# Splitting the expert weights without a scaling pass, with the casts on ScalarE and the differences on VectorE

## Chip, cores and metric

One core of one Trainium2 chip. The metric is the device time of one execution in microseconds (us), the median of several runs. Engine names are those of the profile: PE is TensorE, DVE is VectorE, ACT is ScalarE, POOL is GpSimd, SP is SyncE, which issues DMAs.

## What is computed

A cross-attention layer and a mixture-of-experts layer over 64 batches of 128 tokens of width 128, with 16 heads and 8 experts, all inputs and outputs in fp32.

```
x = x + xattn(layernorm(x), ctx_1024, ctx_1024, bias, Wq, Wk, Wv, Wp)   # x (64,128,128), ctx (64,120,128)
x = x + ffn(layernorm(x), gate_w, w_gate, w_up, w_down)
# ffn: affinity = softmax(x @ gate_w.T); each expert takes its top 32 tokens of a batch
h = silu(x_in @ w_gate) * (x_in @ w_up); out[idx] += gating * (h @ w_down)
```

The change touches neither the mathematics nor the experts' part. It touches how the weights `w_gate`, `w_up`, `w_down` are prepared while the attention runs.

## The kernel before

The kernel has two parts, one after the other: `attention`, up to about 750 us in the profile, and `experts` after it.

Products are taken in fp16 in two halves: each fp32 operand is split into an upper half (its fp16 rounding, `_hi`) and a lower half (the fp16 rounding of what is left, `_lo`), and three fp16 products are summed. Every split is a cast followed by a subtraction, on whichever engines the program names.

`attention` runs a software pipeline of slots `t`, one batch each. A slot has four steps `g`, one for each group of four heads. In slot `t` the scores, softmax and split of the probabilities are those of batch `t-1`, the Q, K, V products those of batch `t`, the normalisation of `x` that of batch `t+1`, and the product with V and the output projection lag by four and eight steps. Slots from `t` = 5 on are a loop of two slots in each round. Each engine has its own queue in program order, and semaphores tie them; nothing reorders work.

The queues around the change, for a slot `t`:

- **DVE**, step 0: statistics of `x` (L464), scores to `neg` and its minimum (L472, four heads), `bn_aggr` into `mv` (L488), reciprocal of the row sums (L509), `v_lo` (L514), `o_sb` (L522), lower half of the probabilities of the step before (L542). Step 1: L472, normalised `xn` of batch `t+1` (L494), L509, L514, L522, normalised `xn2` of batch `t-4` (L536), L542. Step 2: L472, L509, L514, L522, L542. Step 3: L472, residual sum (L499), L509, L514, L522, statistics (L529), L542.
- **POOL**: four times the pair "upper half of the probabilities" (`upper_parts`, L287) and "lower half of o" (`lower_o`, L295). Between them stand the epsilon (L306) and the power -0.5 (L312) for the normalisation, the split of the context (L319, L332), the split of `xn` (L339, L341), the split of `xn2` into `xg_hi` and `xg_lo` (L353, L361), and for one slice of 192 columns of the expert weights in a slot: scaling by 16 into `wsc` (L326), upper half `ffn_hi` (L348), lower half `ffn_lo` (L358).
- **ACT**, each step: `v_hi` (L405), `qk` (L411), upper half of o (L419), four exponentials (L443); in step 3 also L428 and L433, in step 0 L436.
- **SP**, each slot: four DMA transposes of the split probabilities and o (L247), one for each step. The transpose of step `g` waits for L542 of that step's probabilities, which DVE runs at the end of step `g+1`. After the first of them in a slot come the loads of `x` (L212) and of the context (L216) for batch `t+2`; after the second comes the load of the next weight slice into `wst` (L226). L464 of the next slot waits for the `x` and context loads.
- **PE**, each step: scores (L590), V product, output projection (L617 to L619) and product with V (L633 to L635), both of which wait for a transpose, then Q and K products (L575 to L577).

`wst` has two buffers; the load of a slice waits for `ffnw_ready` of the slice two before. `alone(engine)` is a no-op that carries a wait by itself.

Of the kernel before, what the change touches and what calls it, by code (L numbers as in the profile page):

```python
# [12 lines left out]
EPS = 1e-5  # L13
# [60 lines left out]
def attention(nc, v):  # L74
# [8 lines left out]
    with ExitStack() as ctx:  # L83
# [22 lines left out]
        wsc = sb("wsc", [D, WCH], F32)  # L106
# [42 lines left out]
        ctx_ready, ffnw_ready = sem("ctx_ready"), sem("ffnw_ready")  # L149
        pool_chain = sem("pool_chain")  # L150
# [21 lines left out]
        def live(b):  # L172

            return not isinstance(b, int) or 0 <= b < B
# [87 lines left out]
        def _(pool):  # L262
# [35 lines left out]
            def slot(t, par):  # L298
                c = chain(t)
                at = slice(t * WCH, (t + 1) * WCH) if isinstance(t, int) else bass.ds(t * WCH, WCH)  # L300
# [3 lines left out]
                pool.wait_ge(stats_ready, t + 2)  # L304
                alone(pool)
                pool.tensor_scalar(vpe[:, :], mv[:, :, 1], EPS, None, ALU.add).then_inc(pool_chain, 1)  # L306
                pool.wait_ge(pool_chain, c[0])
                if some(upto(t + 1)):
                    pool.wait_ge(xn_ready, upto(t + 1))
                if some(t - 4):  # L310
                    pool.wait_ge(xn2_ready, t - 4)
                pool.tensor_tensor(rstd[:, :], vpe[:, :], half[:, :], ALU.pow).then_inc(rstd_ready, 1)  # L312
# [7 lines left out]
                if live(t):  # L320

                    if some(t):
                        pool.wait_ge(ffnw_ready, t)
                    pool.wait_ge(loaded_ffn, (t + 1) * 16)
                    alone(pool)
                    pool.tensor_scalar(wsc[:, :], wst[par][:, :], WSCALE, None, ALU.mult).then_inc(pool_chain, 1)  # L326
                upper_parts(t, 0)
                lower_o(t, 1)
                if live(t + 1):

                    pool.wait_ge(pool_chain, c[1])
                    pool.tensor_tensor(ctx_lo[i][:, :], ctx_f[i][:, :], ctx_hi[i][:, :],  # L332
                                       ALU.subtract).then_inc(ctx_ready, 1)

                    pool.wait_ge(xn_ready, t + 2)
                    if some(t + 1):
                        pool.wait_ge(xT_written, t + 1)
                    alone(pool)
                    pool.tensor_copy(xn_hi[:, :], xn[:, :]).then_inc(pool_chain, 1)  # L339
                    pool.wait_ge(pool_chain, c[3])  # L340
                    pool.tensor_tensor(xn_lo[:, :], xn[:, :], xn_hi[:, :], ALU.subtract).then_inc(xn_parts_ready, 1)  # L341
                upper_parts(t, 1)
                lower_o(t, 2)
                if live(t):

                    pool.wait_ge(pool_chain, c[2])
                    alone(pool)
                    pool.tensor_copy(ffn_hi[:, at], wsc[:, :]).then_inc(pool_chain, 1)  # L348
                if live(t - 4):

                    pool.wait_ge(xn2_ready, t - 3)
                    alone(pool)
                    pool.tensor_copy(xg_hi[:, t - 4, :], xn2[:, :]).then_inc(pool_chain, 1)  # L353
                upper_parts(t, 2)
                lower_o(t, 3)
                if live(t):
                    pool.wait_ge(pool_chain, c[4])
                    pool.tensor_tensor(ffn_lo[:, at], wsc[:, :], ffn_hi[:, at], ALU.subtract).then_inc(ffnw_ready, 1)  # L358
                if live(t - 4):
                    pool.wait_ge(pool_chain, c[5])  # L360
                    pool.tensor_tensor(xg_lo[:, t - 4, :], xn2[:, :], xg_hi[:, t - 4, :],  # L361
                                       ALU.subtract).then_inc(xg_ready, 1)
                upper_parts(t, 3)

            def chain(t):

                def before(lag, each):
                    return each * (t - lag) if not isinstance(t, int) else each * min(max(t - lag, 0), B)  # L370
                c = 1 + (t + 1) + before(-1, 2) + before(0, 2) + before(4, 1)
                out = [c + 1]
                for batch in (t + 1, t, t + 1, t, t - 4):
                    out.append(out[-1] + (1 if live(batch) else 0))
                return out
# [4 lines left out]
        def _(act):  # L380
# [10 lines left out]
            def step(t, par, g):  # L391
# [42 lines left out]
                if gw == GROUPS - 1 and live(tw - 4):  # L434
                    act.wait_ge(logits_written, tw - 3)
                    nc.scalar.copy(logits[:, tw - 4, :], gate_out).then_inc(logits_ready, 1)  # L436
                if live(t - 1):

                    act.wait_ge(neg_ready, n + 1)
                    if some(n - 1):  # L440
                        act.wait_ge(p_lo_ready, n - 1)
                    for i in range(GH):
                        e = nc.scalar.activation(probs[g % 2][:, i, :], neg[g % 2][:, i, :], ACT.Exp,  # L443
                                                 bias=negmax[g % 2][:, i:i + 1], scale=-1.0)
                    e.then_inc(probs_ready, 1)
# [5 lines left out]
        def _(dve):  # L451
            dve.wait_ge(const_ready, 11)

            def step(t, par, g):
# [55 lines left out]
                if live(tw):  # L510
# [5 lines left out]
                                            v_hi[pw][0:K, at, 0:DH], ALU.subtract).then_inc(v_lo_ready, 1)  # L516
                if live(b4):
# [12 lines left out]
                if g == 1 and live(t - 4):  # L530
# [3 lines left out]
                    if some(t - 4):  # L534
                        dve.wait_ge(xg_ready, t - 4)
                    nc.vector.tensor_scalar(xn2[:, :], x_sb[:, t - 4, :], mv[:, 1, 0:1], rstd[:, 1:2],  # L536
                                            ALU.subtract, ALU.mult).then_inc(xn2_ready, 1)
                b1, g1 = behind(t, g, 1)
# [747 lines left out]
```

## Time and profile before

| | us |
|---|---|
| median of 3 runs | 1086.35 (1084.44 to 1086.76) |
| the profiled execution | 1088.91 |
| its span (first to last instruction) | 1086.8 |

| engine | busy us | share of the span |
|---|---|---|
| PE | 1003.1 | 92% |
| DVE | 900.8 | 83% |
| POOL | 881.3 | 81% |
| ACT | 811.6 | 75% |

The page's 40 slices show DVE, POOL and PE at 8 to 9 tenths in each slice up to the 27th, and the DMA engines at 8; after that, in the experts' part, DVE and POOL are at 4 to 7 and DMA at 1 to 2. The granted TensorE clock is full in all slices of the attention part. A row of the stretches view gives the stretch, its length, the busy us and instructions of PE, of PE's weight loads, of DVE, ACT and POOL, the granted clock, the DMA engines' share and GB/s. A row of the timeline reads: start, duration, engine, line, operation, output and inputs, and, where the engine was idle just before, for how long and who ended it. Two records of one engine that follow each other overlap by some 0.08 us on DVE and 0.04 us on POOL, so what an instruction costs its queue is the distance of the starts.

### The profile page before, as it was taken

The page shows a single profiled execution, that of the slowest core. Times are in us where ns is not written, and L with a number is a line of the kernel's source. Part 1 is how long each engine was busy: PE and PEld are TensorE (multiplying, and loading weights), DVE is VectorE, ACT ScalarE, POOL GpSimd, SP SyncE. Part 2 cuts the span into 40 slices and gives each one's busy share as a digit, 9 for nine tenths or more (in the row PEclk, how much of TensorE's full clock was granted, in tenths as well). Part 3 has the DMA queues.
Part 4 walks back from the last instruction along what each step waited for, and adds up shares of the span by engine and source line. Part 5 has one row for each costly group of instructions (what it writes and reads, how often), then busy time and mean ns, then how long its engine had stood idle before and what let it go on. Part 6 is the DMA issues. An engine that isn't in the chain of part 4 may idle for free. (4 is left out here: it accounts for less than half of the span.)

```text
span 1086.8 us, 47397 instructions
## 1 busy us (share of the span) xinstructions
PE 1003.1 (92%) x13640; PEld 810.8 (75%) x13640; DVE 900.8 (83%) x3848; ACT 811.6 (75%) x2408; POOL 881.3 (81%) x1411
## 2 busy tenths in 40 slices
PE   4889999999999999999999999984799999999995
PEld 3777888888888888888888888873366666666664
DVE  4999999999999999999999999994756565665553
ACT  5887888888888888888888888871476667566562
POOL 7789999999999999999999999983077767677673
PEclk9999999999999999999999999995599999999998
DMA  3998887888888887888888888882001121111112
GB/s 101 161 152 157 162 167 154 169 160 163 162 159 163 165 164 154 166 160 162 161 160 162 164 167 158 170 153 49 1 21 29 30 67 30 39 55 32 50 49 68
DMA packets 440585, 130.91 MB, mean 120 GB/s; under 512 B 417504, under 2 KB 433888, under 8 KB 440544
## 3 DMA queue, kind: packets, MB, share of 16 engines
q1 hardware_dynamic: 439680, 128.24, 60.7%
q10 hardware_dynamic: 864, 2.16, 0.6%
q8 instruction: 21, 0.34, 0.1%
q14 instruction: 20, 0.16, 0.1%
HBM read 16.58 MB, written 4.19 MB: 19 GB/s over the span
## 5 line engine op out<-in xcount | busy, mean ns | idle before, releaser
L443 ACT ACTIVATE probs<-neg,negmax 128x120 f32<-128x120 f32 x1024 | 320.8, 386 | 109.0 <-DVE negmax L472 108.7
L472 DVE CUSTOM_DVE_ANT_0 neg<-bk_s,bias_sb 128x120 f32<-128x120 f32 x1024 | 225.9, 274 | 3.1 <-PE bk_s L590 2.3
L1133 POOL TENSOR_TENSOR hid<-hid_f,hid 128x512 f16<-128x512 f32 x128 | 167.7, 1313 | 74.9 <-ACT hid L1087 73.9
L542 DVE TENSOR_TENSOR parts<-probs,parts 128x480 f16<-128x480 f32 x256 | 210.8, 824 | 3.1 <-POOL parts L287 2.4
L590 PE MATMUL bk_s<-qk 64*128 64x120 f32 x2048 | 181.4, 295 | 12.5 <-DVE negmax L472 7.2
L295 POOL TENSOR_TENSOR parts<-o_sb,parts 128x256 f16<-128x256 f32 x256 | 172.1, 672 | 9.0 <-ACT parts L419 5.5
L590 PEld LDWEIGHTS bk_s<-qk 64*128 64x128 f32 x2048 | 136.2, 186 | 35.7 <-issue 18.1
L1187 DVE TENSOR_TENSOR hid_f<-bk_u,silu 128x512 f32<-128x512 f32 x128 | 88.3, 691 | 85.9 <-ACT silu L1080 35.0
L287 POOL CAST parts<-probs 128x480 f16<-128x480 f32 x256 | 150.5, 588 | 9.9 <-ACT probs L443 6.1
L411 ACT COPY qk<-bk_a 128x496 f32<-128x496 f32 x256 | 145.9, 570 | 2.3 <-PE bk_a L577 2.3
L633 PE MATMUL bk_o<-v_hi,w_f 120*128 120x65 f16 x1024 | 121.4, 196 | 0.6 <-DMA w_f<-parts 0.4
L635 PE MATMUL bk_o<-v_hi,w_f 120*128 120x65 f16 x1024 | 120.8, 193 | 0.0
L634 PE MATMUL bk_o<-v_lo,w_f 120*128 120x64 f16 x1024 | 120.3, 192 | 0.0
L575 PE MATMUL bk_a<-xT,w_hi 128*128 128x128 f16 x512 | 113.8, 222 | 5.2 <-ACT qk L411 2.6
L617 PE MATMUL bk_y<-wp_hi,w_f 128*128 128x128 f16 x512 | 101.5, 223 | 16.4 <-DMA w_f<-parts 14.6
L577 PE MATMUL bk_a<-xT,w_hi 128*128 128x128 f16 x512 | 112.3, 219 | 0.0
L576 PE MATMUL bk_a<-xT,w_lo 128*128 128x128 f16 x512 | 112.2, 219 | 0.0
L419 ACT CAST parts<-o_sb 128x256 f16<-128x256 f32 x256 | 105.2, 411 | 8.6 <-DVE o_sb L522 8.6
L1080 ACT ACTIVATE silu<-bk_g 128x512 f32<-128x512 f32 x128 | 78.1, 610 | 44.6 <-PE bk_g L970 43.3
L576 PE MATMUL bk_a<-ctx_hi,w_lo 128*128 128x120 f16 x512 | 111.0, 217 | 0.0
L577 PE MATMUL bk_a<-ctx_lo,w_hi 128*128 128x120 f16 x512 | 111.0, 217 | 0.0
L575 PE MATMUL bk_a<-ctx_hi,w_hi 128*128 128x120 f16 x512 | 110.9, 217 | 0.0
(166 smaller groups left out, 3591.3 us busy)
## 6 DMA issues: line engine op xcount, KB each, us to landing
y_all<-y SPq DMA_DIRECT2D x128, 64.0 KB, 2.0
wst<-ffn_w SPq DMA_DIRECT2D x64, 96.0 KB, 2.5
w_f<-parts SPq DMA_TRANSPOSE x260, 3.8
x_sb<-x SPq DMA_DIRECT2D x64, 64.0 KB, 2.3
out<-x_sb SPq DMA_DIRECT2D x16, 256.0 KB, 2.0
ctx_f<-ctx_t SPq DMA_DIRECT2D x64, 60.0 KB, 2.0
w_f<-wqkv_t ACTq DMA_DIRECT2D x3, 512.0 KB, 5.5
wp_sb<-wp_t ACTq DMA_DIRECT2D x1, 512.0 KB, 5.9
```

The costliest lines, as they stand in the source:

```text
L287: pool.tensor_copy(p_parts[g][:, 0, :, 0:K], probs[g % 2][:, :, :]).then_inc(p_hi_ready, 1)
L295: pool.tensor_tensor(o_parts[g5][:, 1, :, :], o_sb[g5 % 2][:, :, :], o_parts[g5][:, 0, :, :], ALU.subtract).then_inc(o_lo_ready, 1)
L411: nc.scalar.copy(qk[pw][:, gw, :], bk_a[:, 0:QK]).then_inc(qk_ready, 1)
L443: e = nc.scalar.activation(probs[g % 2][:, i, :], neg[g % 2][:, i, :], ACT.Exp, bias=negmax[g % 2][:, i:i + 1], scale=-1.0)
L472: r = nc.vector.tensor_tensor_reduce(out=neg[g % 2][:, i, :], in0=bk_s[i % 2][:, (i // 2) * K:(i // 2 + 1) * K], in1=bias_sb[:, :], scale= ...
L542: nc.vector.tensor_tensor(p_parts[g1][:, 1, :, 0:K], probs[g1 % 2][:, :, :], p_parts[g1][:, 0, :, 0:K], ALU.subtract).then_inc(p_lo_ready, 1)
L575: nc.tensor.matmul(out, lh, rh, start=True, stop=False)
L576: nc.tensor.matmul(out, ll, rh, start=False, stop=False)
L577: return nc.tensor.matmul(out, lh, rl, start=False, stop=True)
L590: m = nc.tensor.matmul(bk_s[h][:, j * K:(j + 1) * K], qk[p1][r, g, j * S:(j + 1) * S], qk[p1][r, g, GP * S + j * K:GP * S + (j + 1) * K], ...
L633: nc.tensor.matmul(bk_o[:, i * OW:(i + 1) * OW], ph, v_hi[p2][0:K, h, :], start=True, stop=False)
L1133: nc.gpsimd.tensor_tensor(hid[1][par][:, ic, :], hid_f[ic % 2][:, :], hid[0][par][:, ic, :], ALU.subtract).then_inc(hid_lo_ready, 1)
```

## The change

The scaling pass over a weight slice is gone, and its buffer `wsc` with it. ACT casts the slice with the scale 16 straight from `wst` to `ffn_hi` in step 1, ahead of the exponentials, and casts `xn2` to `xg_hi` in step 2, also ahead of them. DVE forms `ffn_lo` = 16 `wst` - `ffn_hi` in one instruction in step 2, ahead of L542, and adds the epsilon (`vpe`) in step 0, between L514 and L522. POOL keeps the power, the subtraction for `xg_lo`, and the rest. Three semaphores tie the new hand-overs.

```diff
@@ gpsimd, slot
-                pool.wait_ge(stats_ready, t + 2)
+                pool.wait_ge(vpe_ready, t + 2)
                 alone(pool)
-                pool.tensor_scalar(vpe[:, :], mv[:, :, 1], EPS, None, ALU.add).then_inc(pool_chain, 1)
-                pool.wait_ge(pool_chain, c[0])
                 if some(upto(t + 1)):
                     pool.wait_ge(xn_ready, upto(t + 1))
                 if some(t - 4):
                     pool.wait_ge(xn2_ready, t - 4)
+                alone(pool)
                 pool.tensor_tensor(rstd[:, :], vpe[:, :], half[:, :], ALU.pow).then_inc(rstd_ready, 1)
...
-                if live(t):
-
-                    if some(t):
-                        pool.wait_ge(ffnw_ready, t)
-                    pool.wait_ge(loaded_ffn, (t + 1) * 16)
-                    alone(pool)
-                    pool.tensor_scalar(wsc[:, :], wst[par][:, :], WSCALE, None, ALU.mult).then_inc(pool_chain, 1)
                 upper_parts(t, 0)
...
-                if live(t):
-
-                    pool.wait_ge(pool_chain, c[2])
-                    alone(pool)
-                    pool.tensor_copy(ffn_hi[:, at], wsc[:, :]).then_inc(pool_chain, 1)
-                if live(t - 4):
-
-                    pool.wait_ge(xn2_ready, t - 3)
-                    alone(pool)
-                    pool.tensor_copy(xg_hi[:, t - 4, :], xn2[:, :]).then_inc(pool_chain, 1)
...
-                if live(t):
-                    pool.wait_ge(pool_chain, c[4])
-                    pool.tensor_tensor(ffn_lo[:, at], wsc[:, :], ffn_hi[:, at], ALU.subtract).then_inc(ffnw_ready, 1)
                 if live(t - 4):
-                    pool.wait_ge(pool_chain, c[5])
+
+                    pool.wait_ge(xg_hi_ready, t - 3)
+                    alone(pool)
@@ scalar, step, ahead of the exponentials
+                if g == 1 and live(t):
+
+                    at = slice(t * WCH, (t + 1) * WCH) if isinstance(t, int) else bass.ds(t * WCH, WCH)
+                    act.wait_ge(loaded_ffn, (t + 1) * 16)
+                    alone(act)
+                    nc.scalar.activation(ffn_hi[:, at], wst[par][:, :], ACT.Copy, scale=WSCALE).then_inc(ffn_hi_ready, 1)
+                if g == 2 and live(t - 4):
+
+                    act.wait_ge(xn2_ready, t - 3)
+                    alone(act)
+                    nc.scalar.copy(xg_hi[:, t - 4, :], xn2[:, :]).then_inc(xg_hi_ready, 1)
@@ vector, step, between v_lo and o_sb
+                if g == 0:
+
+                    dve.wait_ge(stats_ready, t + 2)
+                    if some(t + 1):
+                        dve.wait_ge(rstd_ready, t + 1)
+                    alone(dve)
+                    nc.vector.tensor_scalar(vpe[:, :], mv[:, :, 1], EPS, None, ALU.add).then_inc(vpe_ready, 1)
@@ vector, step, ahead of L542
+                if g == 2 and live(t):
+
+                    at = slice(t * WCH, (t + 1) * WCH) if isinstance(t, int) else bass.ds(t * WCH, WCH)
+                    dve.wait_ge(ffn_hi_ready, t + 1)
+                    alone(dve)
+                    nc.vector.scalar_tensor_tensor(out=ffn_lo[:, at], in0=wst[par][:, :], scalar=WSCALE, in1=ffn_hi[:, at],
+                                                   op0=ALU.mult, op1=ALU.subtract).then_inc(ffnw_ready, 1)
```

## Rows read from the trace of the kernel before

**Rows 1.** Stretch 100 to 660 us of the attention part: busy time by engine.

```profile
100.00:660.00 560.00, 543.92 (x8526) 478.06 (x8524) 546.52 (x2778) 477.16 (x1565) 522.49 (x959) 1.00 0.84 162
```

**Rows 2.** Timeline of DVE in one slot: start, duration, line, idle time before.

```profile
301.04 0.29 DVE L464 BATCH_NORM_STATS2 stats<-x_sb 128x6 f32 x1 [0.37 <-DMA ctx_f<-ctx_t]
...
302.09 0.24 DVE L488 BATCH_NORM_AGGREGATE mv<-stats 128x2 f32<-128x6 f32 x2
...
302.63 0.41 DVE L522 TENSOR_TENSOR o_sb<-bk_o,rsum 128x256 f32<-128x256 f32 x1
302.96 0.65 DVE L542 TENSOR_TENSOR parts<-probs,parts 128x480 f16<-128x480 f32 x1
...
304.33 0.46 DVE L494 TENSOR_SCALAR xn<-x_sb,mv,rstd 128x128 f32 x1
304.59 0.20 DVE L509 RECIPROCAL rsum<-bk_o 128x4 f32<-128x4 f32 x1
...
305.32 0.75 DVE L536 TENSOR_SCALAR xn<-x_sb,mv,rstd 128x128 f32 x1
306.00 0.88 DVE L542 TENSOR_TENSOR parts<-probs,parts 128x480 f16<-128x480 f32 x1
306.80 0.27 DVE L472 CUSTOM_DVE_ANT_0 neg<-bk_s,bias_sb 128x120 f32<-128x120 f32 x1
...
308.35 0.87 DVE L542 TENSOR_TENSOR parts<-probs,parts 128x480 f16<-128x480 f32 x1
...
311.08 0.77 DVE L542 TENSOR_TENSOR parts<-probs,parts 128x480 f16<-128x480 f32 x1
312.00 0.29 DVE L464 BATCH_NORM_STATS2 stats<-x_sb 128x6 f32 x1 [0.16 <-issue]
```

**Rows 3.** Timeline of SP's DMA issues in the same slot.

```profile
307.18 1.43 SPq L247 DMA_TRANSPOSE w_f<-parts  x1
...
309.78 0.33 SPq L216 DMA_DIRECT2D ctx_f<-ctx_t  x1
```

**Rows 4.** Lines L464 and L216, 100 to 660 us: durations, first and last start, landing.

```profile
L464 DVE BATCH_NORM_STATS2 stats<-x_sb x51: 280/294/297, 101.7 to 656.7; 128x6 f32 x51
...
DMA to landing us min/median/max: 1.8/2.0/2.2
```

**Rows 5.** Timeline of POOL in the same slot.

```profile
302.49 0.22 POOL L306 TENSOR_SCALAR vpe<-mv 128x2 f32<-128x2 f32 x1 [0.29 <-DVE mv L488]
302.80 0.72 POOL L312 TENSOR_TENSOR rstd<-vpe,half 128x2 f32<-128x2 f32 x1
...
304.00 0.72 POOL L326 TENSOR_SCALAR wsc<-wst 128x192 f32<-128x192 f32 x1 [0.24 <-DMA wst<-ffn_w]
...
305.32 0.67 POOL L295 TENSOR_TENSOR parts<-o_sb,parts 128x256 f16<-128x256 f32 x1
305.95 0.41 POOL L332 TENSOR_TENSOR ctx_lo<-ctx_f,ctx_hi 128x120 f16<-128x120 f32 x1
306.31 0.72 POOL L339 CAST xn_hi<-xn 128x128 f16<-128x128 f32 x1
...
308.64 0.78 POOL L348 CAST ffn_hi<-wsc 128x192 f32 x1
...
310.78 0.55 POOL L358 TENSOR_TENSOR ffn_lo<-wsc,ffn_hi 128x192 f32 x1
```

**Rows 6.** Timeline of ACT in the same slot.

```profile
304.16 0.41 ACT L419 CAST parts<-o_sb 128x256 f16<-128x256 f32 x1
304.47 1.26 ACT L443 ACTIVATE probs<-neg,negmax 128x120 f32<-128x120 f32 x4
...
307.72 1.25 ACT L443 ACTIVATE probs<-neg,negmax 128x120 f32<-128x120 f32 x4 [0.97 <-DVE negmax L472]
```

**Rows 7.** Line L546: the same DVE instruction as the new one, on 1024 columns.

```profile
L546 DVE SCALAR_TENSOR_TENSOR wp_lo<-wp_sb,wp_hi x1: 1215/1215/1215, 22.9 to 22.9; 128x1024 f16<-128x1024 f32 x1
```

**Rows 8.** Timeline of PE: the projection that waits for a transpose.

```profile
306.42 0.23 PE L617 MATMUL bk_y<-wp_hi,w_f 128*128 128x128 f16 x1 [0.17 <-DMA w_f<-parts]
```

More of the change, by code:

```diff
@@ L105, in attention @@
         wst = two("wst", [D, WCH], F32)
-        wsc = sb("wsc", [D, WCH], F32)
         stats = sb("stats", [S, 2, 6], F32)
@@ L149, in attention @@
         ctx_ready, ffnw_ready = sem("ctx_ready"), sem("ffnw_ready")
+        ffn_hi_ready, xg_hi_ready = sem("ffn_hi_ready"), sem("xg_hi_ready")
+        vpe_ready = sem("vpe_ready")
         pool_chain = sem("pool_chain")
@@ L299, in slot @@
                 c = chain(t)
-                at = slice(t * WCH, (t + 1) * WCH) if isinstance(t, int) else bass.ds(t * WCH, WCH)
                 i = (par + 1) % 2
                 lower_o(t, 0)
-                pool.wait_ge(stats_ready, t + 2)
+                pool.wait_ge(vpe_ready, t + 2)
                 alone(pool)
-                pool.tensor_scalar(vpe[:, :], mv[:, :, 1], EPS, None, ALU.add).then_inc(pool_chain, 1)
-                pool.wait_ge(pool_chain, c[0])
                 if some(upto(t + 1)):
@@ L329, in slot @@
                 if live(t + 1):
-                    pool.wait_ge(pool_chain, c[1])
+                    pool.wait_ge(pool_chain, c[0])
+                    alone(pool)
                     pool.tensor_tensor(ctx_lo[i][:, :], ctx_f[i][:, :], ctx_hi[i][:, :],
@@ L339, in slot @@
                     pool.tensor_copy(xn_hi[:, :], xn[:, :]).then_inc(pool_chain, 1)
-                    pool.wait_ge(pool_chain, c[3])
+                    pool.wait_ge(pool_chain, c[1])
+                    alone(pool)
                     pool.tensor_tensor(xn_lo[:, :], xn[:, :], xn_hi[:, :], ALU.subtract).then_inc(xn_parts_ready, 1)
@@ L343, in slot @@
                 lower_o(t, 2)
-                if live(t):
-                    pool.wait_ge(pool_chain, c[2])
-                    alone(pool)
-                    pool.tensor_copy(ffn_hi[:, at], wsc[:, :]).then_inc(pool_chain, 1)
-                if live(t - 4):
-                    pool.wait_ge(xn2_ready, t - 3)
-                    alone(pool)
-                    pool.tensor_copy(xg_hi[:, t - 4, :], xn2[:, :]).then_inc(pool_chain, 1)
                 upper_parts(t, 2)
                 lower_o(t, 3)
-                if live(t):
-                    pool.wait_ge(pool_chain, c[4])
-                    pool.tensor_tensor(ffn_lo[:, at], wsc[:, :], ffn_hi[:, at], ALU.subtract).then_inc(ffnw_ready, 1)
                 if live(t - 4):
-                    pool.wait_ge(pool_chain, c[5])
+                    pool.wait_ge(xg_hi_ready, t - 3)
+                    alone(pool)
                     pool.tensor_tensor(xg_lo[:, t - 4, :], xn2[:, :], xg_hi[:, t - 4, :],
@@ L365, in chain @@
             def chain(t):
[L369 to L375, printed above, removed]
+                hi = 2 * (t + 1) if not isinstance(t, int) else 2 * min(t + 1, B)
+                return [1 + hi + (k if live(t + 1) else 0) for k in (1, 2)]
             slots(pool, slot)
```

## Prediction, made before the changed kernel was run

> **What bounds the kernel now.** I read the slices of the page first: only the attention part (to about 750 us) contains what the change edits, so the experts' part is carried over as it is. Then the stretches [rows 1]: over 560 us DVE is busy 546.5, PE 543.9, POOL 522.5, ACT 477.2, and the DMA engines 84%. DVE is the fullest queue, and the change adds to it; a reader would stop here and forecast a slowdown. The timeline of one slot [rows 2] says more. DVE's only idle time in the slot stands before L464, and what ends it is the context load. That closes a loop:
>
> - L464 starts at 301.04; the second L542 of the slot ends at 306.88, 5.84 later [rows 2];
> - that end frees SP, which issues the transpose at 307.18 and, behind it, the two loads, the context at 309.78: 2.90 after 306.88 [rows 3];
> - the context lands 2.0 after its issue [rows 4], at 311.78, and L464 follows at 312.00, 0.22 later [rows 2].
>
> Sum 5.84 + 2.90 + 2.0 + 0.22 = 10.96, the slot. The mean slot is (656.7 - 101.7) / 50 = 11.10 [rows 4]. So a slot has two halves of different worth. The first half, L464 to the second L542 (steps 0 and 1 of DVE), is in the loop and counts fully. The second half (steps 2 and 3) runs beside SP and the loads, which take 5.12 from 306.88. The next L472 starts at 306.80, and the slot's last L542 ends at 311.85, so L464 could start at 311.77 [rows 2], the records overlapping by 0.08: DVE needs 4.97 and the loads let it go 0.23 later.
>
> **What stretches DVE.** L542 takes 0.65, 0.88, 0.87, 0.77 in the four steps [rows 2], for the same 480 columns. 
>
> **The change part by part, for the first half.**
> - *Epsilon on DVE*: two columns. The nearest row is L488, two such small instructions in 0.24, so 0.08 to 0.12 each. Bounds 0.05 and 0.26 (L494); I take 0.08, all in the loop. Its waits are for L488, two instructions older, and for the last power, long done.
> - *Power on POOL*: before, L306 starts 0.16 after `mv` is written (302.33 to 302.49) and L312 at 302.80 [rows 5]. New: the epsilon starts at 302.63 in L522's old place, ends near 302.77, and POOL starts 0.16 to 0.25 later, 302.93 to 303.02, against L542 at 303.04. If the power goes first, it ends at 303.7; if L542 does, the power waits for it to 303.60 and ends near 304.3. Its reader L494 now stands at 304.41, so neither costs DVE.
> - *Scaling pass gone (L326)*: 0.72 and the 0.24 wait for `wst` in front of it. L295 of step 1, now at 305.32, then depends on L419 (ends 304.57 [rows 6]) or on POOL's queue: 304.65 with the early power, 305.0 with the late one (power to 304.25, then 0.20 for L319, the distance from L312's end to L326 less the wait, and 0.60 for L287, from L326's end to L295).
> - *What DVE meets*: late power: L295 at 305.0 still covers L536 (305.40), then the pattern of before, in which the next L472 comes 1.48 after L295's start (305.32 to 306.80 [rows 2, 5]): 306.48. Early power: L332 at 305.28 covers L536 to 305.68, L339 (0.29 alone) holds L542 to 305.95, and 305.95 + 0.56 = 306.51. Both give about 306.50 in place of 306.80: gain 0.30, net of the epsilon. In slots where `wst` lands later the pile-up is lighter already, so over all slots I take 0.24.
>
> **Second half.**
> - *`ffn_lo` on DVE*: L546 on 1024 columns takes 1.215 [rows 7], L542 on 480 takes 0.65 at its shortest [rows 2]; that is 1.04 ns a column, so 192 take 0.35 and cost the queue 0.27, 0.30 with its no-op. It reads two SBUF operands as L542 does, so POOL can hold it. It stands 1.55 after L472 (306.80 to 308.35), at 308.05, near L295 of step 2: wait 0 to 0.38.
> - *L348 and L358 gone from POOL*: 1.33 by their rows. L542 of step 2 meets an idle POOL (the next exponentials end near 308.7, 0.3 before their 308.97 [rows 6]): gain 0.22. L542 of step 3 meets `xg_lo` or nothing: 0 to 0.12, I take 0.
> - Sum: 4.97 + 0.30 - 0.22 = 5.05, up to 5.43. From 306.50 that ends at 311.55 to 311.93; the loads allow 306.58 + 5.12 = 311.70. So the loads stay the bound, or DVE passes them by 0.23 at most.
>
> **On the other queues, at nothing.** ACT: `ffn_hi` costs less than L419's 0.31 for 256 columns (304.16 to 304.47 [rows 6]); it delays the exponentials of step 1, and the idle 0.97 before those of step 2 swallows it and `xg_hi`. Its wait for `wst` has the exponentials queued behind it; the slice landed at 304.00 or before [rows 5], 0.5 before ACT asks. If that cover were gone, the wait would eat into the same 0.97. `ffn_hi` is ready some 3 us before DVE asks for it. SP: no issue moves; the `wst` load now waits for a DVE instruction of the slot before, done. PE: L617 waited 0.17 for a transpose at 306.42 [rows 8]; that transpose hangs on the same loop, so it keeps its distance to L464, while DVE's reader comes 0.3 earlier; what it may wait falls into the second half. Start and tail: the last normalisation loses a hand-over, under 0.5 once.
>
> **Sum.** A slot gains the smaller of the two: 0.24 if the loads bind, 0.30 - 0.23 = 0.07 if DVE's second half is held fully. I take 0.20, for the loads mostly. Of 64 slots 56 are full ones: 56 x 0.20 = 11.2 us. Against the profiled execution 1088.9 - 11.2 = 1077.7; the median of the runs is 2.5 below it, so 1075.
>
> **A rule against a row.** L312 ran from 302.80 to 303.52 and L542, which began in it at 302.96, took 0.65, its shortest [rows 2, 5]: this POOL instruction held nothing. The Trainium skill, "SBUF — State Buffer", section "SBUF: two separate sides", says that the port pair of the two engines is an exclusive lock which whoever starts first keeps for the whole instruction. By that rule L542 would have ended at 304.08, not 303.61. For the casts and subtractions above row and rule go the same way.
>
> **Rivals.**
> - *A, the power holds L542 of step 0.* It would then cost up to 303.7 - 303.04 = 0.66 a slot in the loop: -0.20 + 0.66 = +0.46, 56 times, 26 us: 1112. L312 beside L542 today speaks against it; that the power now starts closer to L542, for it. It is what the rule just cited would do.
> - *B, slower by the queue that is fullest.* The new instruction lands on the start of a 0.67 L295, and the first half keeps its 0.65 of losses because the delayed L295 moves with DVE. Then the first half is 5.84 + 0.08, the second 4.97 + 0.30 + 0.63 - 0.22 = 5.68, the slot 5.84 + 5.68 = 11.52 less overlap, +0.35 over the mean: +20 us, 1106. It decides when the second half passes 5.12 + 0.08 + what the first gains. Against: POOL loses 2.3 us a slot (L306, L326, L348, L358 [rows 5]) of 11.10 x 522.5 / 560 = 10.4 [rows 1], so it stands idle more.
> - *C, the loop keeps its length.* POOL's order re-forms, L536 and L542 lose 0.55 as before, the 0.08 is added and the second half is hidden: gain 0 to 0.1, 1081 to 1089.
> - *D, both halves get clear.* L295 ends before L536 and `xn_hi` is behind L542: first half 5.3, gain 0.4 to 0.5, 1058 to 1064.
> - *E, it doesn't do what it says:* a table switch on ACT for the scaled copy. L389 is a scaled copy too, and the trace has no table load between it and the exponentials; under 1 in 100.
>
> **How the numbers follow.** Forecast (gain 0.1 to 0.33, 1068 to 1081) 0.50; C 0.18; D 0.10; A 0.05; B 0.17. The range takes in the forecast, C, half of D and the milder B: 1064 to 1092. A measurement tells about 0.2%, 2.2 us, from no change: faster 0.50 + 0.10 + 0.08 of C = 0.68, same 0.10, slower 0.22.
>
> **What would show it.** L464 still ended by the context load, now 10.85 to 10.95 apart; the second L542 ending 5.5 to 5.6 after L464; L295 of step 1 at 4.0 or earlier after L464; L542 of step 2 at 0.65; the new instruction at 0.35, or up to 0.7 if held. Wrong if L542 of step 0 grows beyond 0.65, if L494 waits for the power, or if L464 starts with no idle before it and the slot is over 11.1.

## The result and the profile after

| | median us | runs |
|---|---|---|
| before | 1086.55 | 12 (1084.14 to 1089.13) |
| after | 1083.17 | 12 (1079.80 to 1084.69) |

The ratio after to before is 0.9962, with a 95% interval of 0.9952 to 0.9972: faster by 3.4 us. The direction was forecast, the size was not: 11 us were. The profiled execution has a span of 1080.4 us.

In the stretches view of the changed kernel POOL has lost its work, as meant (522.5 to 400.1 us), and ACT has taken some (477.2 to 501.3), beside [rows 1]:

```profile
100.00:660.00 560.00, 546.68 (x8574) 480.98 (x8572) 542.65 (x2893) 501.32 (x1674) 400.11 (x711) 1.00 0.85 163
```

The timeline of DVE in one slot answers to [rows 2]. L453 is the old L464, L461 the old L472, L483 the old L494 (`xn`), L532 the old L536 (`xn2`), L545 the old L542 (lower half of the probabilities):

```profile
299.78 0.30 DVE L453 BATCH_NORM_STATS2 stats<-x_sb 128x6 f32 x1 [0.41 <-DMA ctx_f<-ctx_t]
...
301.36 0.16 DVE L512 TENSOR_SCALAR vpe<-mv 128x2 f32<-128x2 f32 x1
301.43 0.42 DVE L518 TENSOR_TENSOR o_sb<-bk_o,rsum 128x256 f32<-128x256 f32 x1
301.76 0.65 DVE L545 TENSOR_TENSOR parts<-probs,parts 128x480 f16<-128x480 f32 x1
...
303.13 0.67 DVE L483 TENSOR_SCALAR xn<-x_sb,mv,rstd 128x128 f32 x1
303.72 0.17 DVE L498 RECIPROCAL rsum<-bk_o 128x4 f32<-128x4 f32 x1
...
304.45 0.36 DVE L532 TENSOR_SCALAR xn<-x_sb,mv,rstd 128x128 f32 x1
304.73 0.74 DVE L545 TENSOR_TENSOR parts<-probs,parts 128x480 f16<-128x480 f32 x1
305.39 0.27 DVE L461 CUSTOM_DVE_ANT_0 neg<-bk_s,bias_sb 128x120 f32<-128x120 f32 x1
...
306.94 0.34 DVE L539 SCALAR_TENSOR_TENSOR ffn_lo<-wst,ffn_hi 128x192 f32 x1
307.20 0.65 DVE L545 TENSOR_TENSOR parts<-probs,parts 128x480 f16<-128x480 f32 x1
...
309.71 0.64 DVE L545 TENSOR_TENSOR parts<-probs,parts 128x480 f16<-128x480 f32 x1
310.60 0.29 DVE L453 BATCH_NORM_STATS2 stats<-x_sb 128x6 f32 x1 [0.25 <-DMA ctx_f<-ctx_t]
```

Two things stand here. In the second half both L545 are at their shortest (0.65 and 0.64, against 0.87 and 0.77), and L539 takes 0.34: that half stays hidden, as forecast. In the first half L532 and L545 have also shrunk (0.36 and 0.74, against 0.75 and 0.88), but `xn` (L483) has grown from 0.46 to 0.67, and what it costs its queue from 0.26 to 0.59 (303.13 to 303.72). The loss has moved from one instruction to another. The timeline of POOL, beside [rows 5], says why:

```profile
301.75 1.21 POOL L311 TENSOR_TENSOR rstd<-vpe,half 128x2 f32<-128x2 f32 x1 [0.76 <-DVE vpe L512]
302.91 0.28 POOL L318 CAST ctx_hi<-ctx_f 128x120 f16<-128x120 f32 x1
303.13 0.59 POOL L288 CAST parts<-probs 128x480 f16<-128x480 f32 x1
303.68 0.67 POOL L296 TENSOR_TENSOR parts<-o_sb,parts 128x256 f16<-128x256 f32 x1
304.31 0.41 POOL L325 TENSOR_TENSOR ctx_lo<-ctx_f,ctx_hi 128x120 f16<-128x120 f32 x1
304.67 0.28 POOL L332 CAST xn_hi<-xn 128x128 f16<-128x128 f32 x1
```

The power (L311) starts at 301.75, 0.01 ahead of L545 of step 0 on DVE, and takes 1.21 where it took 0.72: it ends at 302.96, 0.55 after L545. POOL's queue behind it is late, and the cast of the probabilities (L288) starts at 303.13, exactly with `xn`, which ends 0.08 after it. This is no chance of one slot. By line, from 100 to 660 us (durations shortest, median, longest, then first and last start), for L453, L311 and L483:

```profile
L453 DVE BATCH_NORM_STATS2 stats<-x_sb x51: 294/295/299, 100.9 to 652.7; 128x6 f32 x51
...
L311 POOL TENSOR_TENSOR rstd<-vpe,half x51: 1089/1206/1210, 102.8 to 654.7; 128x2 f32<-128x2 f32 x51
...
L483 DVE TENSOR_SCALAR xn<-x_sb,mv,rstd x51: 661/666/669, 104.2 to 656.1; 128x128 f32 x51
```

The power is held in every slot, and `xn` takes 0.66 or more in every slot. The mean slot is (652.7 - 100.9) / 50 = 11.04, against 11.10 [rows 4]; 0.06 on 56 slots is 3.4 us, the whole of the result. Slot by slot in the timelines, over 50 slots, the first half (L464 to the end of the second L542) has a mean of 5.82 before and 5.80 after, the second half 5.06 and 4.91, and the idle time ahead of L464 0.22 and 0.33. Inside the first half the terms nearly cancel: against the kernel before, L545 of step 0 starts 0.14 later in the mean of these slots, `xn` is longer by 0.28, and `xn2` and the second L545 are shorter by 0.26 and 0.20.

Slots come in two kinds, the two of a round of the loop. The first half takes 5.69 in one and 5.91 in the other. Rows of L542 / L545 of step 0 in the other kind, and of what stands ahead of `o_sb` or in its old place, before (its slot starts at 312.00 [rows 2]) and after (its slot starts at 310.60):

```profile
313.70 0.41 DVE L522 TENSOR_TENSOR o_sb<-bk_o,rsum 128x256 f32<-128x256 f32 x1
314.03 0.65 DVE L542 TENSOR_TENSOR parts<-probs,parts 128x480 f16<-128x480 f32 x1
```
```profile
312.40 0.16 DVE L512 TENSOR_SCALAR vpe<-mv 128x2 f32<-128x2 f32 x1
...
312.80 0.65 DVE L545 TENSOR_TENSOR parts<-probs,parts 128x480 f16<-128x480 f32 x1
```

L542 starts 2.03 into the slot before, and L545 2.20 into it after, so with the epsilon this queue is 0.17 later here; in the kind shown above 1.98 against 1.92 [rows 2], 0.06. Of the 0.17, 0.10 are there when the epsilon starts: at 1.80 into the slot, where `o_sb` started at 1.70. No run explains these 0.10.

### The profile page after: what moved, and what is told of

Its sections match the earlier page's. It is cut to its first block and busy times, and to the rows that moved or that the text cites. A ratio compares the mean times of both kernels' runs of the same rounds, so it can differ in the third digit from the quotient of the medians.

```text
span 1080.4 us, 47391 instructions
## 1 busy us (share of the span) xinstructions
PE 1001.7 (93%) x13640; PEld 810.5 (75%) x13640; DVE 895.2 (83%) x3981; ACT 839.0 (78%) x2536; POOL 724.7 (67%) x1086
## 5 line engine op out<-in xcount | busy, mean ns | idle before, releaser
L461 DVE CUSTOM_DVE_ANT_0 neg<-bk_s,bias_sb 128x120 f32<-128x120 f32 x1024 | 226.2, 275 | 3.3 <-PE bk_s L593 2.2
L288 POOL CAST parts<-probs 128x480 f16<-128x480 f32 x256 | 151.9, 593 | 95.2 <-ACT probs L432 95.2
L296 POOL TENSOR_TENSOR parts<-o_sb,parts 128x256 f16<-128x256 f32 x256 | 172.0, 672 | 48.8 <-ACT parts L397 48.8
L545 DVE TENSOR_TENSOR parts<-probs,parts 128x480 f16<-128x480 f32 x256 | 171.3, 669 | 0.0
L311 POOL TENSOR_TENSOR rstd<-vpe,half 128x2 f32<-128x2 f32 x69 | 77.2, 1118 | 68.2 <-DVE vpe L512 68.2
L1090 ACT CAST hid<-hid_f 128x512 f16<-128x512 f32 x128 | 80.7, 630 | 39.5 <-DVE hid_f L1190 39.2
```

The costliest lines, as they stand in the source:

```text
L288: pool.tensor_copy(p_parts[g][:, 0, :, 0:K], probs[g % 2][:, :, :]).then_inc(p_hi_ready, 1)
L296: pool.tensor_tensor(o_parts[g5][:, 1, :, :], o_sb[g5 % 2][:, :, :], o_parts[g5][:, 0, :, :], ALU.subtract).then_inc(o_lo_ready, 1)
L461: r = nc.vector.tensor_tensor_reduce(out=neg[g % 2][:, i, :], in0=bk_s[i % 2][:, (i // 2) * K:(i // 2 + 1) * K], in1=bias_sb[:, :], scale= ...
L545: nc.vector.tensor_tensor(p_parts[g1][:, 1, :, 0:K], probs[g1 % 2][:, :, :], p_parts[g1][:, 0, :, 0:K], ALU.subtract).then_inc(p_lo_ready, 1)
```

## The experiments

Two questions were open: is the loop through SP and the context load real, and did the late power eat the gain. Each kernel was timed beside the kernel before on the same chip. The first four (`e1_eps_pool` to `e4_loads_first`) ran on another chip than the rest. There the kernel before took 1094.24 us, on the other 1087.5 to 1087.6, so ratios are compared, not times. The traces show where the 6.6 us come from: the context load takes 2.08 to 2.13 in the mean from issue to landing on the first chip, and 1.98 to 2.01 on the other, and 56 x 0.1 is some 6 us in a kernel whose slots wait for it. A kernel whose slots don't wait for it should not pay these 6 us, so its ratio on the first chip should come out too low by some 0.6%; that is worked out, not run. That bears on `e2_eps_only` and `e4_loads_first`; their slot lengths are the safer numbers.

**Epsilon back on GpSimd (`e1_eps_pool`).** The changed kernel, without the DVE instruction and with

```diff
-                pool.wait_ge(vpe_ready, t + 2)
+                pool.wait_ge(stats_ready, t + 2)
                 alone(pool)
+                pool.tensor_scalar(vpe[:, :], mv[:, :, 1], EPS, None, ALU.add).then_inc(vpe_ready, 1)
+                pool.wait_ge(vpe_ready, t + 2)
                 ...
                 alone(pool)
```

> The changed kernel with the epsilon alone put back on GpSimd, where it was. Theory 1 (late power): behind v_lo the epsilon makes the power start with L542 of step 0, wait for it (1.15 us instead of 0.72), and push GpSimd's cast of the probabilities of step 0 onto the start of DVE's xn, which then costs 0.33 more in the loop. With the epsilon back, the power takes 0.72 again, xn costs 0.26 of the queue, the first half of a slot is 5.35 to 5.50 us instead of 5.80, and the kernel takes 1062 to 1069 us. Theory 2 (the first half keeps its losses wherever GpSimd's work stands; only DVE's 0.07 to 0.17 us for the epsilon come back): first half 5.65 to 5.75, 1074 to 1080 us.

Measured: 1077.83 us, ratio 0.9854 (0.9835 to 0.9874). It is 1.1% better than the changed kernel's ratio; on the scale of the main result it is 0.9854 x 1086.55 = 1070.7 us, between what the two theories said. The trace holds both cases side by side. Timelines of DVE and POOL in one slot (starts at 318.69), then in the slot before it (starts at 307.02); L540 is the old L542, L485 `xn`, L313 the power, L288 the cast of the probabilities:

```profile
320.60 0.65 DVE L540 TENSOR_TENSOR parts<-probs,parts 128x480 f16<-128x480 f32 x1
...
321.97 0.34 DVE L485 TENSOR_SCALAR xn<-x_sb,mv,rstd 128x128 f32 x1
...
323.34 0.74 DVE L540 TENSOR_TENSOR parts<-probs,parts 128x480 f16<-128x480 f32 x1
```
```profile
320.53 0.72 POOL L313 TENSOR_TENSOR rstd<-vpe,half 128x2 f32<-128x2 f32 x1 [0.17 <-POOL vpe L306]
...
321.43 0.59 POOL L288 CAST parts<-probs 128x480 f16<-128x480 f32 x1
```
```profile
309.06 0.65 DVE L540 TENSOR_TENSOR parts<-probs,parts 128x480 f16<-128x480 f32 x1
...
310.43 0.70 DVE L485 TENSOR_SCALAR xn<-x_sb,mv,rstd 128x128 f32 x1
```
```profile
308.56 0.22 POOL L306 TENSOR_SCALAR vpe<-mv 128x2 f32<-128x2 f32 x1 [0.27 <-DVE mv L479]
309.08 1.20 POOL L313 TENSOR_TENSOR rstd<-vpe,half 128x2 f32<-128x2 f32 x1 [0.30 <-POOL vpe L306]
...
310.47 0.58 POOL L288 CAST parts<-probs 128x480 f16<-128x480 f32 x1
```

Where the power starts 0.07 ahead of L540 (320.53, 320.60), it takes 0.72, L288 runs while DVE is at the scores, and `xn` takes 0.34. Where it starts 0.02 behind (309.08, 309.06), it takes 1.20, L288 meets `xn`, and `xn` takes 0.70. The first half is 5.39 and 5.78. Theory 1 is right in one kind of slot; the other kind, in which POOL's queue reaches the power a little later, I had not counted with.

Why it is later there can be read beside the kernel before. The edit puts the epsilon back, but not all of POOL's old queue: the change had also put a no-op (`alone`) directly ahead of the power, and it is still there. The same kind of slot in the kernel before, which starts at 312.00:

```profile
313.54 0.22 POOL L306 TENSOR_SCALAR vpe<-mv 128x2 f32<-128x2 f32 x1 [0.16 <-DVE mv L488]
313.93 0.72 POOL L312 TENSOR_TENSOR rstd<-vpe,half 128x2 f32<-128x2 f32 x1 [0.17 <-POOL vpe L306]
```

The epsilon starts 1.54 into the slot in both kernels. The power follows 0.39 after it here and 0.52 after it in `e1_eps_pool` (0.31 and 0.40 in the other kind). So the no-op goes with 0.09 to 0.13 of lateness, and that is enough to put the power from 0.10 ahead of DVE's instruction to 0.02 behind it. No run takes out the no-op by itself.

**The epsilon alone (`e2_eps_only`).** The kernel before, with the epsilon on DVE behind `v_lo` as in the change, and with the change's no-op ahead of the power; nothing else is changed.

```diff
-                pool.wait_ge(stats_ready, t + 2)
+                pool.wait_ge(vpe_ready, t + 2)
                 alone(pool)
-                pool.tensor_scalar(vpe[:, :], mv[:, :, 1], EPS, None, ALU.add).then_inc(pool_chain, 1)
-                pool.wait_ge(pool_chain, c[0])
                 ...
+                alone(pool)
                 pool.tensor_tensor(rstd[:, :], vpe[:, :], half[:, :], ALU.pow).then_inc(rstd_ready, 1)
```

> The kernel before with the epsilon alone moved to DVE, behind v_lo. Both theories: the power takes about 1.15 us. Theory 1: GpSimd's scaling pass then meets xn instead of the cast, and L295 of step 1 starts about 4.7 after L464 instead of 4.3, behind L536; L542 meets it or slips ahead, first half 5.5 to 6.0, 1075 to 1092 us. Theory 2: only the epsilon's own 0.07 to 0.17 us are added, first half 5.9 to 6.0, 1091 to 1096 us.

Measured: 1110.30 us, ratio 1.0142 (1.0114 to 1.0170). Both expectations were too low: this part of the change alone makes the kernel 1.4% slower, and the slot goes from 11.10 to 11.46. POOL, then DVE (L543 is `xn2`, L549 the old L542; the slot starts at 300.00):

```profile
304.35 0.58 POOL L288 CAST parts<-probs 128x480 f16<-128x480 f32 x1
304.91 0.67 POOL L296 TENSOR_TENSOR parts<-o_sb,parts 128x256 f16<-128x256 f32 x1
```
```profile
304.38 0.63 DVE L543 TENSOR_SCALAR xn<-x_sb,mv,rstd 128x128 f32 x1
304.97 1.12 DVE L549 TENSOR_TENSOR parts<-probs,parts 128x480 f16<-128x480 f32 x1
```

With POOL's queue late, `xn2` begins 0.03 behind L288 and is held, and L549 begins 0.06 behind L296 and loses 0.47. What is new here is the second: `xn2` takes 0.63 in the mean of the slots, as before (0.62), while L549 of step 1 takes 1.12 and that of step 2 1.11, against 0.94 and 0.93. So the late power costs through the POOL instructions that it pushes onto instructions of DVE, and which these are depends on the rest of the two queues.

**Epsilon one instruction earlier (`e3_eps_early`).** The changed kernel with the DVE instruction behind the reciprocal (L498) in place of behind `v_lo`.

```diff
                     nc.vector.reciprocal(rsum[:, :], o[:, :, DH]).then_inc(rsum_ready, 1)
+                if g == 0:
+                    ...
+                    nc.vector.tensor_scalar(vpe[:, :], mv[:, :, 1], EPS, None, ALU.add).then_inc(vpe_ready, 1)
```

> The changed kernel with the epsilon on DVE but one instruction earlier, behind the reciprocal and ahead of v_lo (about 0.3 us earlier). Theory 1: the power starts 0.25 us ahead of L542, takes 0.72, and the cast of the probabilities is clear of xn: first half 5.45 to 5.60, 1066 to 1074 us. Theory 2: no change against the changed kernel beyond 2 us, 1081 to 1085 us.

Measured: 1133.30 us, ratio 1.0360 (1.0339 to 1.0381), far outside both. The power did as theory 1 said: 0.69 in all slots. But theory 1's conclusion, that an unheld power makes a short first half, is false as a rule. DVE, then POOL, in one slot (starts at 303.90):

```profile
307.57 0.77 DVE L483 TENSOR_SCALAR xn<-x_sb,mv,rstd 128x128 f32 x1
...
309.00 0.52 DVE L532 TENSOR_SCALAR xn<-x_sb,mv,rstd 128x128 f32 x1
309.44 1.03 DVE L545 TENSOR_TENSOR parts<-probs,parts 128x480 f16<-128x480 f32 x1
```
```profile
307.59 0.67 POOL L296 TENSOR_TENSOR parts<-o_sb,parts 128x256 f16<-128x256 f32 x1
...
309.01 0.43 POOL L335 TENSOR_TENSOR xn_lo<-xn,xn_hi 128x128 f16<-128x128 f32 x1
309.38 0.58 POOL L288 CAST parts<-probs 128x480 f16<-128x480 f32 x1
```

Three instructions of DVE now start within 0.06 of one of POOL and are all held: `xn` by L296, `xn2` by L335, L545 by L288. The first half is 6.54, 0.74 more than in the changed kernel; some 0.16 of it is not held time, since L545 of step 0 already starts that much later (2.25 against 2.09 into the slot, in the mean). The theory that stands after this run is wider: the first half is DVE's own work plus what the coincidences with POOL cost, and a shift of 0.05 to 0.2 in either queue sets which of them happen. The power held by L545 is the coincidence that the change made.

**Loads ahead of the transpose (`e4_loads_first`).** The changed kernel with one edit in SP's queue:

```diff
                 for g in range(GROUPS):
-                    turn(t, g)
                     if g == 0 and live(t + 2):
                         load_x(t + 2, par)
+                    turn(t, g)
```

> The changed kernel with SP issuing the loads of x and context ahead of the slot's first transpose. Theory of the loop (the slot is the first half plus the 5.24 us of SP and loads): L464 no longer waits for the context, the slot becomes the sum of DVE's two halves, 5.80 + 4.91 - 0.08 = 10.63 instead of 11.04, 1058 to 1066 us. Rival (DVE's wait at L464 only shows where some other engine is the bound, TensorE at 98 percent or the DMA engines at 85): the idle time moves to another place, 1078 to 1085 us.

Measured: 1056.30 us, ratio 0.9648 (0.9631 to 0.9665). The row of L453 gives a slot of (651.0 - 109.0) / 51 = 10.63, the number expected, and the list of what ended DVE's idle time has no entry for L453 any more:

```profile
L453 DVE BATCH_NORM_STATS2 stats<-x_sb x52: 278/281/286, 109.0 to 651.0; 128x6 f32 x52
```

The loop is real, and down to this slot length no other engine ends a wait of L453. By the slots the edit is worth 11.04 - 10.63 = 0.41, or 23 us; the ratio says more, for the reason given above.

**The loop, tried from the other side (`e9_double_lo`).** The changed kernel with the new instruction for `ffn_lo` issued twice, once into a spare buffer: additional work, not needed for the result.

```diff
                 ...
+                    nc.vector.scalar_tensor_tensor(out=spare[par][:, :], in0=wst[par][:, :], scalar=WSCALE, in1=ffn_hi[:, at],
+                                                   op0=ALU.mult, op1=ALU.subtract).then_inc(spare_ready, 1)
                     nc.vector.scalar_tensor_tensor(out=ffn_lo[:, at], in0=wst[par][:, :], scalar=WSCALE, in1=ffn_hi[:, at],
                                                    op0=ALU.mult, op1=ALU.subtract).then_inc(ffnw_ready, 1)
```

> The changed kernel with the new DVE instruction for the lower half of the weights issued twice, once into a spare buffer. Theory of the loop: the second half grows by 0.27 to 0.30 (4.91 to 5.20) and the 0.33 + 0.08 of idle time before L464 takes it: no more than 3 us, ratio 0.996 to 1.000. Rival (DVE's queue is the bound, each instruction costs its time): +0.28 x 57 = 16 us, ratio 1.011.

Measured: ratio 0.9969 (0.9959 to 0.9980), the changed kernel's own. The groups view has the two instructions at their full time, 17 us each over the stretch, and the slot is (653.9 - 100.9) / 50 = 11.06, against 11.04:

```profile
L545 DVE SCALAR_TENSOR_TENSOR ffn_lo<-wst,ffn_hi 128x192 f32 x50 | 17.3, 347 | 0.0
L543 DVE SCALAR_TENSOR_TENSOR spare<-wst,ffn_hi 128x192 f16<-128x192 f32 x50 | 17.2, 343 | 0.0
```

The idle time ahead of the statistics has shrunk from 0.33 to 0.11. An instruction of 0.34 in the second half of the fullest queue costs 0.02 a slot at most, as long as it fits into that idle time.

**Loads first in the kernel before (`e5_before_loads_first`).** The edit of `e4_loads_first`, made to the kernel before.

> The kernel before with the loads of x and context issued ahead of the slot's first transpose. Theory of the loop: the wait at L464 goes, the slot is DVE's 5.82 + 5.06 - 0.08 = 10.80 instead of 11.10, 17 us, ratio 0.984. Without the loop the change is worth its two halves, 10.80 - 10.65 = 0.15 a slot or 0.8 percent, twice what it was worth with it. Rival (the fullest engine is held elsewhere): ratio 0.995 or more.

Measured: 1074.15 us, ratio 0.9873 (0.9857 to 0.9890), somewhat less than forecast. The slot is (654.8 - 110.6) / 50 = 10.88, not 10.80. The power's row shows that the shift has made the same coincidence here:

```profile
L312 POOL TENSOR_TENSOR rstd<-vpe,half x52: 718/959/1214, 101.3 to 656.5; 128x2 f32<-128x2 f32 x52
```

It does so in every second slot: those with a power of 0.72 have a length of 10.60 in the mean, those with 1.21 one of 11.17. With the loop out of the way in both kernels the difference is 10.88 - 10.63 = 0.25 a slot, four times the 0.06 behind the loop. That is not a clean price of the change, since both kernels carry a held power in it, the changed one in all slots and this one in half of them.

**Two old waits moved (`e10_hoist`).** The changed kernel, no work moved: POOL's two waits on results of the slot before stand in front of the wait for the epsilon. One of the two no-ops goes with them to the front, and the other, which had carried the wait for the epsilon, is gone.

```diff
-                pool.wait_ge(vpe_ready, t + 2)
-                alone(pool)
                 if some(upto(t + 1)):
                     pool.wait_ge(xn_ready, upto(t + 1))
                 if some(t - 4):
                     pool.wait_ge(xn2_ready, t - 4)
                 alone(pool)
+                pool.wait_ge(vpe_ready, t + 2)
                 pool.tensor_tensor(rstd[:, :], vpe[:, :], half[:, :], ALU.pow).then_inc(rstd_ready, 1)
```

> The changed kernel with GpSimd's two old waits (normalised x and x1 of the slot before, long over) in front of the wait for the epsilon instead of behind it; no work is moved. Theory 1 (late power): the power starts about 0.1 earlier, at 1.85 to 1.9 after L464 in the slots in which L542 starts at 1.98, is no longer held (0.72 instead of 1.15) and xn is clear of the cast of the probabilities: first half 5.45 to 5.55 there, 5.9 where L542 comes later by sequencing if the power still meets it; ratio to the kernel before 0.975 to 0.985. Theory 2 (the place of the epsilon doesn't matter, the first half keeps its losses): 0.995 to 0.998, as the changed kernel.

Measured: 1065.72 us, ratio 0.9811 (0.9793 to 0.9829). Two waits that are long over and two no-ops stood between the epsilon and the power; without them the power starts 0.15 to 0.26 earlier, and the waits pass while POOL is idle. L452, L310 and L482 are L453, L311 and L483 of the changed kernel:

```profile
L452 DVE BATCH_NORM_STATS2 stats<-x_sb x53: 285/295/296, 100.4 to 658.5; 128x6 f32 x53
...
L310 POOL TENSOR_TENSOR rstd<-vpe,half x52: 688/688/690, 102.3 to 649.8; 128x2 f32<-128x2 f32 x52
...
L482 DVE TENSOR_SCALAR xn<-x_sb,mv,rstd x52: 340/343/346, 103.8 to 651.3; 128x128 f32 x52
```

The power is held in no slot (0.69), `xn` takes 0.34 in all of them, and the slot is (658.5 - 100.4) / 52 = 10.73. The first half is 5.39 and 5.55 in the two kinds. The first half has lost 5.80 - 5.47 = 0.33 in the mean, the amount by which `xn` had been held. This is the gain that the prediction had counted with and more, and all that the edit did was to undo the late power.

**The same with the epsilon on GpSimd (`e7_pool_hoist`).** The edits of `e1_eps_pool` and of `e10_hoist` together.

> The kernel with the epsilon back on GpSimd (first half 5.39 in the slots with the power at 0.72, 5.79 in those with it at 1.2) and in addition the two old waits in front. Theory 1: the power starts 0.1 to 0.2 earlier in both kinds of slot and is held in none: first half 5.35 to 5.45 everywhere, slot 10.65, ratio to the kernel before 0.966 to 0.972. Theory 2: as without the hoist, 0.985.

Measured: 1064.72 us, ratio 0.9794 (0.9777 to 0.9810). The power takes 0.72 in all slots and the first half is 5.43, as expected, but the ratio is outside the expected 0.966 to 0.972. That range did not follow from its own slot: 0.45 a slot are 25 us, a ratio of 0.977. The slot came to 10.71 rather than 10.65 (its second half grew from 4.91 to 5.05; 2.5 us over 52 slots, 0.05 a slot, are waits of DVE's reciprocal, half of them for PE's product with V, and the rest is not explained). Beside `e1_eps_pool` it is the other kind of slot that has recovered. Beside `e10_hoist` (0.9811) it puts DVE's own price for the epsilon at some 0.2%, and the intervals of the two ratios overlap.

**Control (`e12_before_hoist`).** The kernel before with the same waits in front, and one no-op more, which goes to the front with them.

> Control: the kernel before with the same two old waits of GpSimd moved in front of the wait for the statistics. Theory 1: in this kernel the power is held in no slot, and the scaling pass behind it waits for its DMA anyway, so an earlier power brings little: ratio 0.995 to 1.003. Rival (the moved waits save time by themselves, whatever the rest): ratio 0.985, as between the changed kernel and its hoisted form.

Measured: 1084.96 us, ratio 0.9976 (0.9961 to 0.9990). The moved waits are worth 0.2% where the power was not held, against 1.5% (0.9811 to 0.9962) where it was. From the epsilon's start to the power's now pass 0.31 in both kinds of slot, against 0.31 and 0.39: taking the waits away is worth 0 in one kind and 0.08 in the other.

**Both causes removed (`e11_hoist_loads`, `e8_pool_hoist_loads`).** `e10_hoist` with the SP edit of `e4_loads_first`, and `e7_pool_hoist` with it.

> The changed kernel with both edits: GpSimd's two old waits in front, and SP's loads ahead of the first transpose. If both causes add up, the slot is DVE's two halves, 5.47 + 4.91 to 5.03 - 0.08 = 10.30 to 10.42, against 10.65 with the loads alone: ratio 0.945 to 0.952, 1028 to 1036 us. Rival (TensorE or SP, both near 9.9 us a slot, or a transpose that lands late now end the wait): slot 10.55 to 10.65, ratio 0.960 to 0.965.

> The same two edits with the epsilon on GpSimd: first half 5.43, slot 10.25 to 10.40, ratio 0.943 to 0.952. Rival as above: 0.960 to 0.965.

Measured: 1037.81 us, ratio 0.9540 (0.9518 to 0.9562), and 1048.91 us, ratio 0.9639 (0.9616 to 0.9661). Both are above the expected ranges, the first by 0.002, the second by 0.012 (its ratio falls into the rival's range, but without the rival's sign: DVE has no idle time before its statistics there either). The first is the fastest version found, 4.6% under the kernel before and 4.2% under the changed one. Its slot and its stretches:

```profile
L452 DVE BATCH_NORM_STATS2 stats<-x_sb x55: 279/286/289, 99.8 to 656.8; 128x6 f32 x55
```
```profile
100.00:660.00 560.00, 558.52 (x9182) 512.19 (x9181) 559.92 (x3101) 536.72 (x1792) 408.81 (x761) 1.00 0.91 174
```

The slot is 10.31, DVE's two halves back to back (5.43 + 4.97 - 0.08 = 10.32), and DVE is busy in all of the 560 us. In the second version the power is held again in every second slot (1.23 in one kind, 0.72 in the other), and its slot is 10.45. So here the place of the epsilon on DVE is the better one, while in `e1_eps_pool` it was the worse.

## Why the prediction was right or wrong

- *The loop of SP, the loads and the first half:* right. `e4_loads_first` took it away and the slot fell to the sum of DVE's halves; `e9_double_lo` showed the second half to have room for one more such instruction.
- *Rule of the fullest queue:* rightly set aside. DVE's work grew and the kernel did not slow down.
- *Second half:* right in that it stays hidden; its own sum was off, without effect. `ffn_lo` took 0.34 for 0.35 and was not held. L542 of step 2 lost its 0.22 (0.28 in the mean of the slots), and L542 of step 3 its 0.12 as well, which I had put at 0. So the half went from 5.06 to 4.91, where I had it grow by 0.08.
- *Epsilon on DVE at 0.08:* 0.06 in one kind of slot and 0.17 in the other, so 0.115 in the mean of these rows; mis-sized by 0.035 a slot, 2 us in all. `e7_pool_hoist` and `e10_hoist`, which differ in the epsilon's place and its waits alone, give about the same: 0.07 and 0.16.
- *Power on POOL:* the late case came true, in all slots. The power started 1.97 after L453 (the old L464) in one kind, the latest time forecast (303.02 is 1.98 after L464), and 2.30 in the other, where DVE's queue is later too. The no-op that the change puts ahead of the power is part of it (0.09 to 0.13, `e1_eps_pool`), and the prediction had not named it. The step that failed is the sentence "so neither costs DVE". It looked only at the reader of the power, L494, and whether its operand would be there. It left out that POOL's cast (L287, now L288) moves with the power, and that it then starts with L494 and holds it for 0.33. I had put the two side by side in time myself (cast 0.60 ahead of an L295 at 305.0, L494 at 304.41) and had not drawn the conclusion, though it is what I had done for L536 and L542.
- *What DVE meets:* L295 of step 1 starts 3.90 after L464 (303.68), the forecast being 4.0 or earlier; in the other kind 4.12. (The 0.20 put down for L319 is 0.24 by the rows named, 303.52 to 304.00 less the wait of 0.24; it changes nothing here.) But with L494 pushed back by 0.33, L536 no longer meets it. The coincidences forecast there (by its working, about 0.3 for L536 and 0.2 for L542) came to about 0.02 and 0.09. The two errors partly cancel: the next L472 starts 5.61 after L464 in the slot shown and 5.83 in the other kind, against 5.46 forecast and 5.76 before. That the result is a small gain and not a loss is the luck of this cancelling.
- *Sum:* 0.20 a slot forecast, 0.06 measured; 11.2 us against 3.4. `e10_hoist`, in which the power is not held, has 0.37 a slot. The term that was wrong is the 0.24 for the first half, which came to 0.02.
- *Rivals:* A (the power holds L542) did not happen; L545 of step 0 is at 0.65. It was the other way round, L542 holds the power. B did not happen either: `ffn_lo` was not held and the second half shrank. (Its sum leaves out the 0.08 that it names; with it the slot would be 0.42 longer, not 0.35.) C (the loop keeps its length, the first half loses as before) is nearest to the outcome, by another route than the one I gave it. It had 0.18. D's gain of 0.4 to 0.5 is nearly what `e10_hoist` reached (0.37), with the power out of the way.
- *Signs of being wrong:* none of the three came. L542 of step 0 kept its 0.65, L494 did not wait for the power, and there is idle time ahead of L453. The failure showed in what was expected if right: slots 11.04 apart instead of 10.85 to 10.95, and the second L542 ending 5.69 and 5.91 after L464 instead of 5.5 to 5.6.

The rule of the Trainium skill ("SBUF — State Buffer", "SBUF: two separate sides"), that whoever starts first keeps the shared ports for the whole instruction, fits here in that the loser waits for the winner's end: `xn` for L288's, the power for L545's. Who wins is not given by the starts in the records. The power with 0.07 of a lead (320.53 and 320.60) ran its 0.72 beside an L540 of 0.65, so neither waited. With 0.01 of a lead (301.75 and 301.76) it was held. `xn` in `e1_eps_pool`, 0.04 ahead of L288 (310.43 and 310.47), was held too. The measurement decides. Nor does the rule fit L325 and L532: 304.31 to 304.72 covers the start of `xn2` at 304.45, which took 0.36. The prediction's case of an early power had counted on such a hold of L536 by L332; in `e10_hoist`, where the power is early, `xn2` takes 0.34 to 0.38. No run here explains these pairs.

## What to carry to other kernels

Ask first which wait closes the loop from one slot to the next; only the stretch of the fullest queue that lies in that loop counts, and the rest of it is free as long as idle time is left before the loop closes (0.33 a slot here). Where two engines hold each other up, work taken off one moves all that stands behind it, so lay the new timeline of both queues side by side and look at every pair that begins together, not only at the one whose operand has moved. Here a handover that came 0.15 to 0.26 us late ate most of what the change had saved. Old waits and no-ops belong in front of the one wait that is really waited for, and an experiment that puts one instruction back should put back its waits and no-ops as well, or they are tested with it.

## What was not expected of the hardware

- Waits that are long over and no-ops take time in POOL's queue: two of each, taken away from behind the epsilon, brought the power forward by 0.15 to 0.26 (start 1.97 and 2.30 after L453 in the two kinds, 1.82 and 2.04 in `e10_hoist`), and that alone was worth 1.5%. The waits by themselves go with 0 to 0.08 (`e12_before_hoist`), one no-op with 0.09 to 0.13 (`e1_eps_pool`).
- A POOL instruction of two columns is stretched from 0.72 to 1.21 beside a DVE instruction on 480 columns that begins 0.01 behind it (301.75 and 301.76), and keeps its 0.72 where that one begins 0.07 behind it (320.53 and 320.60).
- One DVE instruction of two columns, with its waits and no-op, makes its queue 0.06 later in one slot of a loop round and 0.17 in the other, where 0.10 of it stand before the instruction itself starts.
- The same context load took 2.08 to 2.13 us in the mean on one chip and 1.98 to 2.01 on another, and the kernel before, whose loop contains it, 1094.24 us against 1087.5.
